# Two copies of q and four of k, maxima turned by pairs, and a written order in an attention and experts kernel

## The chip, the cores and the metric

The kernel runs on the eight cores of one Trainium2 chip, which do not talk to each other. Each core has the engines TensorE (PE, with its weight loads as PEld), VectorE (DVE), ScalarE (ACT), GpSimd (POOL) and a queue for transfers (SP). Every engine works through its own instructions in the order in which they were written and waits on semaphores for the others. The time is device microseconds (us) of the slowest core, one launch.

## The reference

One transformer layer on a batch of 4 x 512 tokens of width 128: causal attention with 16 heads of 8 values and rotary positions, and a router that lets each of 8 experts take the 128 tokens with the highest affinity. Both halves are modulated by a vector per batch entry.

```python
mod = (_silu(L0_c) @ L0_wmod).reshape(L0_c.shape[0], 6, 1, -1)
...
h = _layernorm(x, axis=-1) * (1 + ca) + sa
x = x + ga * _L0_attn_ref(h, ...)      # q, k rotated; softmax(causal(q k^T * SCALE)) v, then Wo
h = _layernorm(x, axis=-1) * (1 + cb) + sb
x = x + gb * _L0_ffn_ref(h, ...)       # affinity = softmax(h gate_w^T); top 128 tokens of each expert
...
h = jax.nn.silu(jnp.einsum('bekd,eid->beki', x_in, w_gate)) * jnp.einsum('bekd,eid->beki', x_in, w_up)
x_e = jnp.einsum('beki,edi->bekd', h, w_down)
out = jnp.zeros_like(x).at[bidx, idx].add(gating[..., None] * x_e)
```

## The kernel before

Two cores share a batch entry: each does the whole attention and routing of its 512 tokens and half of the output columns of the experts. It has three parts: a front (modulation, LayerNorm, projections, rotation), attention with the router behind it, and the experts, one after the other.

**Front.** TensorE first runs nine dummy matmuls on an identity (`warm_up`, L593), two matmuls for the modulation (L602), one more dummy, four transpositions of the normed input (L615) and eight projections (L623): k, k_turned, q and q_turned for the first 256 tokens, then for the last 256. DVE rotates the first half, POOL the second, after ACT has copied it out of PSUM. Eight PSUM banks are handed round in turn: each use of a bank (`USES`) waits until its earlier use is read, and which bank a use gets follows from a list of all uses.

**Sets and units.** The 128 rows of q and k are four groups of 32 rows, and a group has four heads of 8 rows. The heads in the same place of the four groups are a set j. One matmul of a score takes the 32 rows of a group, so four of them, one for each group i, run side by side. So that only one head counts, q is copied four times (`q_sets`), each copy with the rows of one set and zero elsewhere. The largest score of each query is subtracted inside the matmul: it is written into a row of q that the head does not use, and in `k_kinds` (two copies of k) that row is -1. Attention goes through eleven units of a query tile t and some sets: units 0 and 1 are tile 1 with two sets each, unit 2 is tile 0 with all four, units 3 to 6 are tile 2 and units 7 to 10 tile 3, with one set each.

**A unit** runs like this: `first_scores(u)` (L634 and the causal mask, L638) puts scores into four banks; DVE takes the maxima, bank by bank (`take_maxima`, L1025); `turn_maxima(u)` turns them by four matmuls a set, each to 32 rows (L688); DVE adds them into q (`place_maxima`, L1034); `second_scores(u)` (L653) computes the scores again, turned and with the maximum off, into four banks; ACT takes exponentials (L483); POOL masks the diagonal tile (L348, semaphore `masked`); `weigh` (L709) multiplies by v, for units in the groups of `WEIGHED`. TensorE's order is a loop over s: second_scores(s), first_scores(s + 2), turn_maxima(s + 1), weigh, and from `FINISH_AFTER` a step of the router for a group of query tiles (tiles 0 and 1, tile 2, tile 3): heads (L740), normed (L745), project (L750), centred (L755), route (L760). The steps `gates` (L725) and `shift` (L733) compute the gates and the shift of the modulation. DVE and ACT loop over s as well, with their router steps at fixed s; `norm_output` (L1042), `add_residual` and `centre` (L1051 to L1065), `take_logits` and `take_affinity` are DVE's, `soften` (L511) is ACT's. The router steps of the last tile stand behind the loop (`TAIL`).

**Experts.** After a transposition of the residual (L795) and five more dummies, each expert has counting, gathering, gate, up, down and scattering. Nothing of this is touched.

Of the kernel before, what the change touches and what calls it, by code (L numbers as in the profile page):

```python
# [25 lines left out]
H, HD = 16, 8  # L26
# [23 lines left out]
WEIGH_AFTER = {1: 0, 2: 1, 3: 2, 5: 3, 7: 4, 9: 5, 10: 6}  # L50
OUT_OF_GROUP = (0, 3, 5, 7)

FINISH_AFTER = {1: [("gates", 0)], 3: [("shift", 0)], 4: [("heads", 0)], 5: [("normed", 0)], 6: [("project", 0)],
                8: [("centred", 0), ("heads", 1)], 9: [("route", 0), ("normed", 1)], 10: [("project", 1)]}
TAIL = [("heads", 2), ("centred", 1), ("normed", 2), ("route", 1), ("project", 2), ("centred", 2), ("route", 2)]

ROTATING = 8
WARM_UP = (9, 1, 5)
# [5 lines left out]
C_T, GATE, AFTER, QMASK, KSCALE, KSHIFT = 0, 1, 1 + E, 1 + E + T, 1 + E + T + SETS, 3 + E + T + SETS  # L65
SMALL = 5 + E + T + SETS
# [5 lines left out]
def score_uses():  # L72

    order = [("modulation", 0), ("xn", 0), ("xn", 1)]
    order += [(n, half) for half in range(2) for n in ("k", "k_turned", "q", "q_turned")]
    order += [("max", 0, i) for i in range(RT)] + [("v", 0)] + [("max", 1, i) for i in range(RT)] + [("turn", 0)]
    for s in range(N_UNITS):
        order += [("exp", s, i) for i in range(RT)]
        if s + 2 < N_UNITS:
            order += [("max", s + 2, i) for i in range(RT)]  # L80
        if s + 1 < N_UNITS:
            order.append(("turn", s + 1))
        if s in WEIGH_AFTER:
            order.append(("out", WEIGH_AFTER[s]))
        order += FINISH_AFTER.get(s, [])
    return order + TAIL

USES = {}
TOTAL = [0] * ROTATING  # L90
for number, name in enumerate(score_uses()):
    USES[name] = (number % ROTATING, TOTAL[number % ROTATING])
    TOTAL[number % ROTATING] += 1

def constants():
# [14 lines left out]
    for v, rows in enumerate(((16, 24), (0, 8))):  # L111
        replaced = np.isin(row, rows)
        small[:, KSCALE + v] = ~replaced
        small[:, KSHIFT + v] = -1.0 * replaced
# [9 lines left out]
def build(nc, x, small, wmod, attn_w, expert_w, rope, bits, out):  # L124
    with ExitStack() as ctx:
# [303 lines left out]
        def _(act):  # L429
# [97 lines left out]
            for s in range(N_UNITS):  # L527
                if s - 1 in WEIGH_AFTER and s - 1 < N_UNITS - 1:
                    copy_out(WEIGH_AFTER[s - 1])
# [724 lines left out]
```

## Time and profile before

| | |
|---|---|
| median of 2 runs | 134.46 us (133.31 to 135.6) |
| profiled execution | 135.04 us |
| its slowest core (5) | span 133.3 us |
| all cores | spans 131.2 to 133.3 us, granted clock 0.790 to 0.799 |
| busy on core 5 | PE 117.5 us (88%), DVE 78.5 (59%), ACT 53.9 (40%), POOL 33.3 (25%) |

### The profile page before, as it was taken

The numbers are of one execution on the slowest core, as the hardware profiler recorded it, in microseconds if no ns is written. First come the engines' busy times: TensorE is split into PE (matmuls) and PEld (weight loads), VectorE is DVE, ScalarE is ACT, GpSimd is POOL, SyncE is SP. The second block draws the span as 40 slices with busy tenths as digits, with TensorE's granted clock in tenths as the row PEclk, the third lists the DMA queues.
The fourth block names the chain that finished last, engine by engine and source line by source line (L and its number), as shares of the span: only waits on it lengthen the run. The fifth ranks groups of instructions, "written<-read, shape, count | busy, mean of one in ns | idle before, by whom it ended". The sixth has DMA issues, their size and how long they took to land.

```text
span 133.3 us, 4406 instructions; the slowest of 8 cores (131.2 to 133.3 us)
## 1 busy us (share of the span) xinstructions
PE 117.5 (88%) x1805; PEld 95.4 (72%) x1805; DVE 78.5 (59%) x265; ACT 53.9 (40%) x124; POOL 33.3 (25%) x86
## 2 busy tenths in 40 slices
PE   4998988999999999599994634989999999999981
PEld 1566867887877868587874323578899899999960
DVE  5855784676546849709015243676885785877331
ACT  3538464606555146061853337143232431333310
POOL 5403803030901110303206127000302303113110
PEclk9999888888888888866886555688888888888887
DMA  3970000634078835240000000000000000000001
GB/s 85 221 206 0 5 0 7 134 106 163 0 248 183 252 116 169 63 174 0 5 5 0 0 0 0 0 0 5 2 0 5 0 0 5 0 0 5 0 2 39
DMA packets 2611, 7.35 MB, mean 55 GB/s; under 512 B 416, under 2 KB 928, under 8 KB 2592
## 3 DMA queue, kind: packets, MB, share of 16 engines
q1 hardware_dynamic: 2448, 7.07, 18.8%
q8 instruction: 14, 0.23, 0.8%
q10 hardware_dynamic: 144, 0.01, 0.1%
q14 instruction: 5, 0.04, 0.1%
HBM read 6.95 MB, written 0.13 MB: 53 GB/s over the span
## 4 chain that ended last, share of the span: by engine, by line
PE 80%; DVE 8%; ACT 5%; issue 4%; POOL 1%; POOLq 0%; DVEq 0%; ACTq 0%
PE bank L653 12%; PE bank L634 9%; PE bank L709 8%; PE bank L871 8%; PE bank L883 7%; PE bank L843 5%; PE bank L593 5%; PE bank L638 3%; PE bank L688 3%; PE bank L897 3%; PE bank L913 3%; PE bank L810 2%; PE bank L851 2%; ACT probs L483 2%; PE bank L829 1%
## 5 line engine op out<-in xcount | busy, mean ns | idle before, releaser
L1025 DVE TENSOR_REDUCE maxima<-bank 128x1 f32<-128x384 f32 (+3 forms) x44 | 26.1, 636 | 18.0 <-PE bank L638 18.0
L483 ACT ACTIVATE probs<-bank 128x512 f32<-128x512 f32 (+1 forms) x44 | 21.1, 563 | 18.0 <-PE bank L653 18.0
L348 POOL TENSOR_SCALAR_AFFINE_SELECT probs<-probs 128x512 f32<-128x512 f32 x16 | 9.9, 635 | 42.8 <-ACT probs L483 39.5
L653 PE MATMUL bank<-q_sets,k_kinds 32*128 32x128 f32 x320 | 16.6, 321 | 2.5 <-issue 1.4
L653 PEld LDWEIGHTS bank<-q_sets,k_kinds 32*128 32x128 f32 x320 | 14.2, 215 | 4.8 <-issue 2.4
L634 PE MATMUL bank<-k_kinds,q_sets 32*128 32x256 f32 (+3 forms) x128 | 16.5, 534 | 0.5 <-DVE q_sets L1003 0.5
L1139 DVE SCALAR_TENSOR_TENSOR beats<-bank,affinity,later 128x512 bf16<-128x512 f32 (+3 forms) x32 | 15.7, 545 | 1.4 <-PE bank L804 1.4
L709 PE MATMUL bank<-probs,v_sb 128*32 128x128 f32 x320 | 12.8, 317 | 1.8 <-POOL probs L348 1.8
L709 PEld LDWEIGHTS bank<-probs,v_sb 128*32 128x32 f32 x320 | 10.6, 128 | 2.5 <-POOL probs L348 2.0
L871 PE MATMUL bank<-x_exp,weights 128*128 128x128 f32 x64 | 10.8, 321 | 0.0
L566 ACT ACTIVATE x_exp<-bank,modulate 128x128 f32<-128x128 f32 x8 | 3.7, 458 | 17.6 <-PE bank L843 17.6
L883 PE MATMUL bank<-x_exp,weights 128*128 128x128 f32 x64 | 10.7, 320 | 0.0
L883 PEld LDWEIGHTS bank<-x_exp,weights 128*128 128x128 f32 x64 | 9.2, 222 | 1.6 <-issue 1.6
L420 POOL CAST y_parts<-y 128x64 bf16<-128x64 f32 x7 | 1.7, 236 | 34.8 <-DVE y L1185 34.8
L638 PEld LDWEIGHTS bank<-bits_sb 32*128 32x128 bf16 x256 | 7.2, 103 | 3.8 <-issue 2.8
L871 PEld LDWEIGHTS bank<-x_exp,weights 128*128 128x128 f32 x64 | 9.2, 222 | 0.5
L634 PEld LDWEIGHTS bank<-k_kinds,q_sets 32*128 32x128 f32 x128 | 8.1, 214 | 1.9 <-issue 0.9
L1176 DVE TENSOR_TENSOR inner<-bank,silu 128x512 f32<-128x512 f32 (+1 forms) x9 | 5.7, 632 | 5.9 <-PE bank L883 5.9
L583 ACT ACTIVATE silu<-bank 128x512 f32<-128x512 f32 (+1 forms) x9 | 4.9, 550 | 9.0 <-PE bank L871 8.9
L593 PE MATMUL bank<-ident_b 128*128 128x512 bf16 x15 | 6.6, 604 | 2.0 <-POOL ident L307 2.0
L843 PE MATMUL bank<-onehot,xn_parts 128*128 128x128 bf16 x96 | 7.7, 239 | 0.4 <-DVE onehot L1157 0.4
L843 PEld LDWEIGHTS bank<-onehot,xn_parts 128*128 128x128 bf16 x96 | 6.8, 108 | 1.0 <-DVE onehot L1157 0.9
(140 smaller groups left out, 180.9 us busy)
## 6 DMA issues: line engine op xcount, KB each, us to landing
weights<-in_expert_w SPq DMA_DIRECT2D x8, 640.0 KB, 5.0
rope_sb<-in_rope SPq DMA_DIRECT2D x2, 256.0 KB, 5.5
x_sb<-in_x SPq DMA_DIRECT2D x1, 256.0 KB, 3.3
attn_sb<-in_attn_w SPq DMA_DIRECT2D x1, 256.0 KB, 4.6
wmod_sb<-in_wmod SPq DMA_DIRECT2D x1, 256.0 KB, 6.1
wmod_sb<-in_wmod SPq DMA_DIRECT2D x1, 128.0 KB, 3.4
attn_sb<-in_attn_w SPq DMA_DIRECT2D x1, 128.0 KB, 5.2
out_x<-result SPq DMA_DIRECT2D x1, 128.0 KB, 1.7
```

The source lines that it names most:

```text
L348: last = pool.affine_select(out=w, in_=w, compare_op=ALU.is_ge, fill=0.0, base=0, pattern=[[0, RT], [1, 128]], channel_multiplier=-1)
L483: act.activation(probs[:, u % 4, i, 0:width(u)], bank[:, bank_of("exp", u, i), 0:width(u)], ACT.Exp, scale=SCALE).then_inc(free[bank_of("e ...
L593: pe.matmul(bank[:, k, :], ident_b[:, :], ident_b[:, :].unsqueeze(1).to_broadcast([128, T, 128]), start=True, stop=True)
L634: last = pe.matmul(at[:, n, :], q_sets[rt, j, t * 128:(t + 1) * 128], k_kinds[rt, j // 2, 0:128 * (t + 1)], start=(n == 0), stop=False)
L638: last = pe.matmul(at[:, slot, 128 * t + 32 * c:128 * (t + 1)], shifted[rt, 96 - 32 * c:224 - 32 * c], causal[rt, 0:128 - 32 * c], start=F ...
L653: last = pe.matmul(at[:, slot, kt * 128:(kt + 1) * 128], k_kinds[rt, j // 2, kt * 128:(kt + 1) * 128], q_sets[rt, j, t * 128:(t + 1) * 128 ...
L709: last = pe.matmul(bank[rows(i), k, column:column + 128], v_sb[:, kt, SETS * i + j, :], probs[:, u % 4, i, at:at + 128], start=(u == WEIGH ...
L843: last = pe.matmul(bank[:, 2, 0:SLOTS], xn_parts[:, t, n, :], onehot[:, e % 2, t, :], start=(t == 0 and n == 0), stop=(t == T - 1 and n == ...
L871: last = pe.matmul(tiles_of(to)[:, k, :], weights[:, e, k * 128:(k + 1) * 128], x_exp[:, e % 2, :], start=True, stop=True)
L883: last = pe.matmul(tiles_of(to)[:, k, :], weights[:, e, INNER + k * 128:INNER + (k + 1) * 128], x_exp[:, e % 2, :], start=True, stop=True)
L1025: dve.tensor_reduce(maxima[:, u % 2, first:first + 120 * (len(sets) - 1) + 1:120], score_bank("max", u, i), AX.X, ALU.max).then_inc(free[b ...
L1139: last = dve.scalar_tensor_tensor(out=beats[:, e % 2, t, 0:width], in0=bank[:, 0, t * 128:S], scalar=affinity[:, t, e:e + 1], in1=later[:, ...
```

## The change

q is copied twice (`q_pairs`: the rows of sets 0 and 1, and of sets 2 and 3), k four times (`k_sets`: the rows of one set, with -1 in the row where that set's maximum stands in q). On the first half DVE makes the copies of q and ACT those of k; on the second half POOL makes those of q. The maxima of two sets lie in one 128 x 128 tile, which a single transposition turns: `TURNED` has seven groups of one or two units, eight transpositions in all. The order of attention is written out step by step for TensorE, ACT and DVE, and the bank of each use stands in a table. `weigh` goes through the key tiles outside and the sets inside, and waits for the mask only at the last key tile. The nine dummies in front are gone; `finish_warm` puts two dummies ahead of five steps behind attention, between the step's wait for its bank and the step.

```diff
-WARM_UP = (9, 1, 5)
+TURNED = [(1, (0,)), (1, (1,)), (0, (0, 1)), (2, (0,)), (2, (1,)), (3, (0,)), (3, (1,))]
+WARM_UP = (0, 1, 5)
...
+    out:0=7 gates:0=5 exp:2:0=0 exp:2:1=4 exp:2:2=7 exp:2:3=5 max:5:0=6 max:5:1=2
...
+    exp:9:3=7 normed:1=1 route:0=4 exp:10:0=3 exp:10:1=0 exp:10:2=2 exp:10:3=5 out:6=1
+    project:1=3 heads:2=1 centred:1=3 normed:2=1 route:1=3 project:2=1 centred:2=1 route:2=1
...
+    for p in range(2):
+        small[:, QMASK + p] = row // 16 == p
     for j in range(SETS):
-        small[:, QMASK + j] = row // HD == j
...
+        small[:, KSCALE + j] = row // HD == j
+        small[:, KSHIFT + j] = -1.0 * (row == (16 + HD * j) % 32)
...
-            pool.wait_ge(q_ready, 2)
...
+            pool.wait_ge(late_ready, 2)
+            for p in range(2):
+                pool.tensor_scalar(q_pairs[:, p, HALVES[1]], qk[:, 0, HALVES[1]], small_sb[:, QMASK + p:QMASK + p + 1],
+                                   None, ALU.mult).then_inc(late_queries, 1)
...
+            def split_keys(half, ready):
+                for j in range(SETS):
+                    act.activation(k_sets[:, j, HALVES[half]], qk[:, 1, HALVES[half]], ACT.Identity,
+                                   bias=small_sb[:, KSHIFT + j:KSHIFT + j + 1],
+                                   scale=small_sb[:, KSCALE + j:KSCALE + j + 1]).then_inc(ready, 1)
...
-                    last = pe.matmul(at[:, n, :], q_sets[rt, j, t * 128:(t + 1) * 128],
-                                     k_kinds[rt, j // 2, 0:128 * (t + 1)], start=(n == 0), stop=False)
+                    last = pe.matmul(at[:, n, :], q_pairs[rt, j // 2, t * 128:(t + 1) * 128],
+                                     k_sets[rt, j, 0:128 * (t + 1)], start=(n == 0), stop=False)
...
-            def turn_maxima(u):
...
+            def turn_maxima(g, *units):
...
+                t, pairs = TURNED[g]
+                k = bank_of("turn", g)
+                for u in units:
                     for i in range(RT):
-                        last = pe.matmul(bank[rows(i), k, n * 128:(n + 1) * 128],
-                                         maxima[:, u % 2, j * 128 + i * ROWS:j * 128 + (i + 1) * ROWS], ident[:, :],
-                                         start=True, stop=True)
+                        when_read(pe, "max", u, i)
+                when_free(pe, "turn", g)
+                for n, p in enumerate(pairs):
+                    last = pe.transpose(bank[:, k, n * 128:(n + 1) * 128], maxima[:, t, p * 128:(p + 1) * 128], ident[:, :])
...
-                    pe.wait_ge(masked, u + 1)
...
+                    for i in range(RT):
+                        when_read(pe, "exp", u, i)
+                    for kt in range(t + 1):
+                        if kt == t:
+                            pe.wait_ge(masked, u + 1)
+                        for n, j in enumerate(sets):
...
+            def finish_warm(n, name, g):
+
+                when_free(pe, name, g)
+                warm_up(n, bank_of(name, g))
+                finish(name, g)
+
...
-            for s in range(N_UNITS):
-                second_scores(s)
...
+            turn_maxima(0, 0)
+            first_scores(2)
+            second_scores(0, 0)
+            turn_maxima(1, 1)
...
+            first_scores(3)
+            second_scores(1, 1)
+            turn_maxima(2, 2)
+            first_scores(4)
+            weigh(0, (0,))
+            finish("gates", 0)
+            second_scores(2, 2)
+            first_scores(5)
+            turn_maxima(3, 3, 4)
+            weigh(1, (1,))
+            second_scores(3, 3)
+            first_scores(6)
...
+            second_scores(7, 5)
+            first_scores(10)
+            weigh(4, (5, 6))
+            finish("centred", 0)
+            second_scores(8, 5)
+            turn_maxima(6, 9, 10)
...
+            second_scores(10, 6)
+            weigh(6, (9,))
+            finish("project", 1)
+            weigh(6, (10,))
```

DVE between the first residual and the second norm_output, before (L1025 takes a bank's maxima, L1034 places a unit's, L1051 to L1065 are residual and centring, L1042 and L1044 norm_output):

```order
L1051 TENSOR_TENSOR x<-bank,x_sb 128x256
L1058 BN_STATS stats<-x 128x6 x2
L1061 BN_AGGR moments<-stats 128x2 x2
L1063 TENSOR_SCALAR var<-moments 128x2
L1065 TENSOR_SCALAR x_centred<-x,moments 128x128 x2
L1025 TENSOR_REDUCE maxima<-bank 128x1
L1034 TENSOR_TENSOR q_sets<-q_sets,bank 128x128
L1025 TENSOR_REDUCE maxima<-bank 128x1 x4
L1034 TENSOR_TENSOR q_sets<-q_sets,bank 128x128
L1025 TENSOR_REDUCE maxima<-bank 128x1 x3
L1042 RECIPROCAL recip<-bank 128x16
L1044 TENSOR_TENSOR o_norm<-bank,recip 128x128
```

The same place after (L1088 takes, L1096 places, L1113 to L1127 residual and centring, L1104 and L1106 norm_output, L1136 logits); the first row places units 7 and 8:

```order
L1096 TENSOR_TENSOR q_pairs<-q_pairs,bank 128x128
L1088 TENSOR_REDUCE maxima<-bank 128x1 x3
L1113 TENSOR_TENSOR x<-bank,x_sb 128x256
L1120 BN_STATS stats<-x 128x6 x2
L1123 BN_AGGR moments<-stats 128x2 x2
L1125 TENSOR_SCALAR var<-moments 128x2
L1127 TENSOR_SCALAR x_centred<-x,moments 128x128 x2
L1088 TENSOR_REDUCE maxima<-bank 128x1 x4
L1096 TENSOR_TENSOR q_pairs<-q_pairs,bank 128x128
L1104 RECIPROCAL recip<-bank 128x16
L1106 TENSOR_TENSOR o_norm<-bank,recip 128x128
L1136 SCALAR_TENSOR_TENSOR logits<-bank,rstd,logit_shift 128x8 x2
```

The placement of units 7 and 8 moved ahead of the residual, that of units 9 and 10 ahead of norm_output.

TensorE from the last weigh to the end of the router, before:

```order
L709 MATMUL bank<-probs,v_sb 32x128 x16
L740 MATMUL bank<-ident,o_raw 128x128 x2
L755 MATMUL bank<-ident,x_centred 128x128
L745 MATMUL bank<-ident,o_norm 128x128
L760 MATMUL bank<-gate_scaled,x_turned 128x8
L750 MATMUL bank<-wo_gated,o_t 128x128
L755 MATMUL bank<-ident,x_centred 128x128
L760 MATMUL bank<-gate_scaled,x_turned 128x8
```

The same steps after, where L604 are the dummies, and L753, L768, L758, L773 and L763 heads, centred, normed, route and project:

```order
L604 MATMUL bank<-ident_b 128x512 x2
L753 MATMUL bank<-ident,o_raw 128x128 x2
L768 MATMUL bank<-ident,x_centred 128x128
L604 MATMUL bank<-ident_b 128x512 x2
L758 MATMUL bank<-ident,o_norm 128x128
L773 MATMUL bank<-gate_scaled,x_turned 128x8
L604 MATMUL bank<-ident_b 128x512 x2
L763 MATMUL bank<-wo_gated,o_t 128x128
L604 MATMUL bank<-ident_b 128x512 x2
L768 MATMUL bank<-ident,x_centred 128x128
L604 MATMUL bank<-ident_b 128x512 x2
L773 MATMUL bank<-gate_scaled,x_turned 128x8
```

Five pairs of dummies came in, each ahead of a step of the last tile.

ACT from unit 8's exponentials on, before (L483 exponentials, L511 soft-max of the router, L519 and L525 parts of the normed tokens, L491 and L497 copies):

```order
L483 ACTIVATE probs<-bank 128x512 x4
L519 ACTIVATE xn_parts<-x_centred,rstd 128x128 x2
L491 COPY o_raw<-bank 128x128
L497 COPY o_t<-bank 128x128
L483 ACTIVATE probs<-bank 128x512 x2
L511 ACTIVATE soft<-logits,soft 128x8 x2
L483 ACTIVATE probs<-bank 128x512 x2
L525 CAST xn_parts<-xn_rest 128x2x128
L491 COPY o_raw<-bank 128x128
```

The same place after (L487 exponentials, L515 soft-max, L523 and L529 parts, L495 and L501 copies):

```order
L487 ACTIVATE probs<-bank 128x512 x4
L523 ACTIVATE xn_parts<-x_centred,rstd 128x128 x2
L487 ACTIVATE probs<-bank 128x512 x4
L495 COPY o_raw<-bank 128x128
L501 COPY o_t<-bank 128x128
L487 ACTIVATE probs<-bank 128x512 x4
L515 ACTIVATE soft<-logits,soft 128x8 x2
L529 CAST xn_parts<-xn_rest 128x2x128
L495 COPY o_raw<-bank 128x128
```

The soft-max of the first router tiles moved from between the last unit's exponentials to behind them, and the parts of the normed tokens from behind unit 9's to ahead of them.

## Rows read from the trace of the kernel before

**Rows 1.** All cores: span in us and mean granted clock of TensorE.

```profile
core 0: 132.1 us, clock 0.799
...
core 5: 133.3 us, clock 0.790
```

**Rows 2.** The page, chain that ended last (core 5): shares by engine.

```profile
PE 80%; DVE 8%; ACT 5%; issue 4%; POOL 1%; POOLq 0%; DVEq 0%; ACTq 0%
```

**Rows 3.** Windows of core 5: length, busy us (instructions), then PEclk, DMA share, GB/s.

```profile
57.00:60.00 3.00, 3.00 (x53) 2.38 (x47) 0.00 (x0) 2.07 (x4) 0.00 (x0) 0.60 0.40 159
...
72.00:74.00 2.00, 1.73 (x32) 1.18 (x24) 0.00 (x0) 0.20 (x1) 1.29 (x3) 0.50 0.00 0
```

**Rows 4.** Timeline of core 5, front: start, us, instructions, idle before and releaser.

```profile
1.97 4.02 PE L593 MATMUL bank<-ident_b 128*128 128x512 bf16 x9 [1.97 <-POOL ident L307]
...
8.05 3.69 PE L623 MATMUL bank<-h_t,attn_sb 128*128 128x256 f32 x16 [0.26 <-ACT h_t L439]
...
11.38 0.62 DVE L1003 TENSOR_SCALAR q_sets<-qk,small_sb 128x256 f32<-128x256 f32 x2
```

**Rows 5.** Chain of waits, core 5, gate matmuls of one expert: start us, us, what.

```profile
93.78 1.29 PE bank L871 x8
```

**Rows 6.** Chain of waits, core 0, first units.

```profile
12.47 1.27 PE bank L634 x16
...
22.07 0.69 DVE maxima L1025
...
23.24 1.55 PE bank L653 x29
...
26.28 1.19 PE bank L688 x32
...
29.87 1.30 PE bank L653 x30
...
32.15 0.41 PE bank L688 x8
```

**Rows 7.** Timeline of core 0, DVE, the operation that frees the gates' bank.

```profile
30.56 0.29 DVE L1015 TENSOR_TENSOR gate_floor<-bank,gate_floor 128x129 f32<-128x129 f32 x1
```

**Rows 8.** Chain of waits, core 0, units 3 to 9.

```profile
39.95 0.68 PE bank L740 x4
...
41.87 1.29 PE bank L634 x7
...
44.01 0.40 PE bank L688 x8
...
47.44 1.05 PE bank L634 x8
...
48.65 0.40 PE bank L688 x8
...
49.80 1.71 PE bank L653 x30
...
51.51 1.01 PE bank L634 x5
...
53.25 0.40 PE bank L688 x8
...
55.23 1.07 issue
...
60.29 0.52 PE bank L653 x4
...
62.80 0.40 PE bank L688 x8
```

**Rows 9.** Chain of waits, core 0, from the last exponentials on.

```profile
67.44 1.08 ACT probs L483 x2
...
69.08 0.98 ACT probs L483 x2
...
70.91 1.30 PE bank L709 x32
```

More of the change, by code:

```diff
@@ L58 @@
 ROTATING = 8
-WARM_UP = (9, 1, 5)
+WARM_UP = (0, 1, 5)
 PIECES = [((0, IT, 3, 4),)] * (E - 1) + [((0, IT // 2, 3, 4), (IT // 2, IT, 0, 2))]
 EXPERT_WIDTH = 2 * INNER + IT * HALF
-C_T, GATE, AFTER, QMASK, KSCALE, KSHIFT = 0, 1, 1 + E, 1 + E + T, 1 + E + T + SETS, 3 + E + T + SETS
-SMALL = 5 + E + T + SETS
+C_T, GATE, AFTER, QMASK, KSCALE, KSHIFT = 0, 1, 1 + E, 1 + E + T, 3 + E + T, 3 + E + T + SETS
+SMALL = 3 + E + T + 2 * SETS
 SHIFTED, CAUSAL, SLOT = 0, 224, 352
 BITS = 352 + SLOTS
[L72 to L76, printed above, removed]
-    for s in range(N_UNITS):
[L78 to L86, printed above, removed]
@@ L96, in constants, with bank_uses @@
+"""
+def bank_uses():
+    uses, total = {}, [0] * ROTATING
+    for line in BANKS.split("\n"):
+        for entry in line.split():
+            name, k = entry.split("=")
+            name = tuple(int(part) if part.isdigit() else part for part in name.split(":"))
+            k = int(k)
+            uses[name] = (k, total[k])
+            total[k] += 1
+    return uses, total
+USES, TOTAL = bank_uses()
 def constants():
@@ L702, in weigh @@
                     t, sets = UNITS[u]
[L703 to L706 removed]
+                    for i in range(RT):
+                        when_read(pe, "exp", u, i)
[3 more added lines that the diff above has]
+                        for n, j in enumerate(sets):
+                            column = (j // 2 - pairs) * 128
                             for i in range(RT):
@@ new lines, in _ @@
+            second_scores(2, 2)
[4 more added lines that the diff above has]
+            first_scores(6)
+            weigh(2, (2,))
+            finish("shift", 0)
+            second_scores(4, 3)
+            first_scores(7)
+            turn_maxima(4, 5, 6)
+            finish("heads", 0)
+            second_scores(5, 4)
+            first_scores(8)
+            weigh(3, (3, 4))
+            finish("normed", 0)
+            second_scores(6, 4)
@@ new lines, in _ @@
+            first_scores(9)
+            turn_maxima(5, 7, 8)
+            finish("project", 0)
+            second_scores(7, 5)
[4 more added lines that the diff above has]
+            turn_maxima(6, 9, 10)
+            finish("heads", 1)
+            weigh(5, (7,))
+            second_scores(9, 6)
+            weigh(5, (8,))
+            finish("normed", 1)
+            finish("route", 0)
+            second_scores(10, 6)
@@ L791, in turn_halves @@
+            weigh(6, (9,))
+            finish("project", 1)
+            weigh(6, (10,))
+            finish_warm(2, "heads", 2)
+            finish("centred", 1)
+            finish_warm(2, "normed", 2)
+            finish("route", 1)
+            finish_warm(2, "project", 2)
+            finish_warm(2, "centred", 2)
+            finish_warm(2, "route", 2)
             def turn_halves():
```

237 lines of the change are left out of this document (109 added, 128 removed).

## The prediction

> **What bounds the kernel now.** I read the cores first, then the share of the chain of waits by engine, then that chain in order of time, the timeline at its joints, and the granted clock by windows. The slowest core is core 5; core 0 is 1.2 us shorter [rows 1]. TensorE carries most of the chain on it [rows 2], so what TensorE does or waits for between the first score matmul and the first expert is what the change can move; the experts behind it (44 us) keep their code. Core 5 is the longer one mainly because its granted clock stood at the lower level, 1.2 GHz (0.50), for part of 57 to 60 us, after it had waited for DVE; it stands there again behind attention, where TensorE waits most of the time [rows 3]. I therefore lay the sum out on core 0, which is free of that fall, and add what sets the slowest core at the end. The profiled execution took 135.04 us, 1.74 more than its longest span, and lies 0.6 above the median of the runs, 134.46. About 2% is what a measurement of this kernel tells from no change.
>
> **Front: no dummies.** Nine matmuls of 512 columns took 4.02 us, 0.447 each, which is the lower clock; the projections behind them, 16 passes of 256 float32 columns, took 3.69 us, 0.231 each [rows 4]. An expert's eight passes of 128 such columns take 1.29 at a granted 0.81 [rows 5], so 256 columns would take 0.32 there and 0.26 at 1.00: the projections run at the upper clock, and a slow pass would take about what a dummy takes. Without the dummies nothing heavy stands ahead of the projections: four one-column passes, one dummy, four transpositions. They start no earlier, since LayerNorm and h_t set their start. Bounds: all fast, 0; all slow, 16 x 0.447 = 7.15, so +3.46. The second half of the projections stands in TensorE's queue ahead of the first scores, so such a delay reaches them whole, but for the 0.5 us they wait for DVE today. Before, TensorE worked on dummies from 1.97 and was at the upper level at 8.05; now it starts some 3 us later and lightly. I take the change halfway through the projections, +1.7 less that wait, **+1.2** to the first scores.
> The Trainium skill ("TensorE: Matmul & The Clock Gate", Part 1, the clock gate) has the slow clock as the default, which activity lifts; that speaks against taking the dummies out. It also puts the whole ramp below 1% of a usual span, which here would be under 1.3 us; the rows allow up to 3.46.
>
> **q in two, k in four.** DVE's two masked copies took 0.62 together and both were waited for [rows 4]; now the first is enough, -0.3, which is hidden when the projections are late. ACT makes four copies of k instead of two of k and two of q, as many as before; POOL gets two new operations on the late half of q. Neither is waited for before first_scores(3), 8 us after the first scores, so I cost them at nothing; if that cover were gone, two POOL operations would cost one to two of its other steps. The number and the shapes of score matmuls are unchanged.
>
> **Turning the maxima.** Sixteen sets took four float32 matmuls each: 0.40 for a unit with one set (44.01 to 44.41), 1.19 for the four of unit 2 [rows 6, 8]. Now there are eight transpositions; the nearest rows are the four of the heads, 0.68, so 0.17 each [rows 8]. In the last eight units that is 8 x 0.40 less 4 x 0.17, **-2.5**; in unit 2, 1.19 less 0.34, -0.85.
> The skill's same page (Terms, the entry on xbus) calls transposition mode four times as fast for float32. By it a transposition would cost an estimated quarter of a float32 matmul; with the 0.10 of a 32-column-wide matmul here the saving would hardly grow. The row with 0.17 decides.
>
> **The order, first stretch** (first scores at 12.47 to the end of second_scores(2) at 31.17 on core 0, 18.7 us) [rows 6]. TensorE stopped twice for DVE; the row at 22.07 and the matmuls at 23.24 show one stop, 1.2 with the turn in it. Now first_scores(2) and (3) stand in those gaps: -2 x 1.0, and -0.85 from unit 2. What comes in: first_scores(4), 0.98 (31.17 to 32.15), moves here from the next stretch; first_scores(3) and (4) must wait for banks that DVE is still reading, at 0.69 a reading about 0.7 and 0.8; and second_scores(2) writes one of its banks (bank 5) where the gates stood. DVE freed the gates' bank at 30.85, 0.98 after TensorE had finished them at 29.87 [rows 6, 7]; that becomes a stop of 1.0. With 0.1 to 0.2 for each new hand-over I get **+0.5**, though a piece of the next stretch is then already done.
>
> **Second stretch** (31.17 to 67.44, 36.3 us). Here the rows show how long a piece takes with and without waits. first_scores of tile 3 takes 1.21 free (47.44 to 48.65) and 2.14 (41.87 to 44.01) and 1.74 (51.51 to 53.25) where DVE is at heads or the residual: 0.93 + 0.53. second_scores of 32 passes takes 1.30 free (29.87), 1.71 (49.80 to 51.51) and 2.51 (60.29 to 62.80): 0.41 + 1.21. One open wait of 1.07 at 55.23 stands ahead of second_scores(8), behind residual and centring on DVE [rows 6, 8]. Together 4.15. The new order places the maxima of units 7 and 8 before the residual, and of 9 and 10 before norm_output(1), so these go. In their place come shorter waits for single banks: laid out by 0.69 a bank on DVE and 0.54 on ACT (half of the first row of [rows 9]), first_scores(5), (7), (8) and (10) wait 0.2 to 0.45 each, and the others 0.1 or so, 2.2 in all. So -0.98 - 2.5 - 4.15 + 2.2 = **-5.4**.
>
> **End of attention** (67.44 to DVE's norm_output(2)) [rows 9]. ACT broke off the last exponentials for the soft-max of the first router tiles (68.52 to 69.08); now that stands behind them: -0.56. TensorE then waited for POOL's mask, from the last exponential at 70.06 to 70.91; now only the last key tile of weigh waits for it, -0.75. Then finish_warm: each step's dummies stand *behind* its wait for the bank. For heads(2), normed(2) and route(2) that bank is the one whose reader the step waits for anyway, so the two dummies do not fill the wait, they follow it: 2 x 0.27 at the granted 0.81 (0.447 x 0.50 / 0.81), 2 x 0.447 at the lower. For heads +0.5. If the clock stays up, weigh (1.30, part of it at 0.50) and the heads lose 0.3. **-1.1**.
>
> **Router tail.** normed(2) and route(2) pay the same 0.55 to 0.89; project(2)'s pair stands beside the logits on DVE, centred(2)'s beside the statistics, and both are hidden unless DVE is quicker than in this trace. Against that stand 0.2 to 0.4 where the clock holds up. Bounds +0.5 and +1.8; **+1.0**.
>
> **Sum on core 0.** +1.2 + 0.5 - 5.4 - 1.1 + 1.0 = -3.8: 132.1 becomes 128.3. The slowest of eight adds a later clock change in the front (0.6) and the spread between cores that have no fall (0.3): 129.2. With 1.74 outside the span, **130.9 us**, 3.1% below the profiled execution and 2.6% below the median.
>
> **Rivals.** *The front is free* (the clock is up by the projections): for it, they hold the 0.3 of q and start as before; against it, nothing else heavy precedes them. -1.8 -0.3 and somewhat less in the tail: 128.5. *The front is all slow*: 16 slow passes and the first score matmuls too, +1.7 beyond mine and about 1.0 behind it: 133.6. The skill's page named above, with the slow clock as the default, is on this rival's side. *The waits come back*: the waits were DVE's and ACT's, which do the same maxima and exponentials, and three quarters of the 4.15 return at other banks; for it, all eight banks are still taken; against it, ahead of second_scores(8) TensorE waited for a placement that DVE had queued behind other work, not for want of DVE's time: +3, 133.9. *Slower*: the clock stays at 0.50 through the first stretch. For it: that stretch now holds stops of 0.7, 0.8 and 1.0, no dummies went before, and core 5 fell to 0.50 after one stop. Against: core 0 stopped 1.07 and did not fall. Some 15 of the 18.7 us are TensorE's; at 0.50 instead of 0.81 they cost 1.6 times as much, +9: 139. From 10 us at the lower level on (6.1 us of work, 0.62 of it added) it eats the gain.
>
> **How the numbers follow.** Forecast 0.50 (128.9 to 132.4), free front 0.17, slow front 0.15, returned waits 0.11, slow clock 0.07. Faster by over 2% means below 131.8: 0.42 of the forecast, the free front and a little: 0.61. Slower, above 137.1: 0.06. Between: 0.33. The range goes from 127.2 (free front, waits a little shorter) to 134.2 (returned waits), leaving out the slow clock and the ends.
>
> **What would show it.** Projections of 0.23 to 0.45 a pass, first scores at 13 to 14.5 us; a stop of about 1 us ahead of second_scores(2) that ends with the gates' bank; second_scores(8) without the open wait; eight turns of under 0.25; weigh of unit 10 starting within 0.2 of the last exponential; pairs of dummies on the chain ahead of heads, normed and route. Wrong if the projections are all fast or all slow, if the stretch from second_scores(2) to second_scores(10) is not near 31 us, or if the clock falls inside it.

## The result and the profile after

The changed kernel takes **122.84 us**, the median of 11 runs (122.33 to 123.89), against 135.40 for the kernel before on the same chips (10 runs, 133.31 to 136.35): a ratio of 0.908, 95% interval 0.904 to 0.911. In many runs of the kernel before, and of the kernels with nine dummies below, some pairs of cores escape the granted 0.81, but the slowest core, which sets the time, stands near it in every one. The forecast was 130.9, in a range of 127.2 to 134.2: the time fell by more than three times as much as forecast, and the prediction is wrong.

The cores of the changed kernel stand at granted clocks near 1, where those of before stood near 0.80 [rows 1]. Two of its eight cores (span in us, mean granted clock):

```profile
core 1: 118.4 us, clock 0.986
...
core 4: 119.9 us, clock 0.955
```

The profiled execution took 122.08 us, 2.2 more than its longest span. TensorE carries less of the chain of waits than before, 72% on the core of the page (span 119.7) against 80% [rows 2]:

```profile
PE 72%; DVE 12%; ACT 6%; issue 4%; DMA 3%; POOL 1%; DVEq 0%; ACTq 0%
```

**The clock** is where most of the time came from. Windows of core 0 before (length, then busy time and instructions of PE, PEld, DVE, ACT and POOL, then the granted clock, DMA share, GB/s): the clock is granted in full during the projections, and stands at 0.81 in the first stretch of scores and in the experts.

```profile
8.00:12.00 4.00, 3.69 (x16) 2.96 (x16) 2.70 (x8) 2.18 (x7) 0.00 (x0) 1.00 0.35 129
...
14.00:20.00 6.00, 5.41 (x121) 4.49 (x110) 5.40 (x9) 3.55 (x9) 2.60 (x4) 0.81 0.01 3
90.00:110.00 20.00, 20.00 (x265) 18.54 (x265) 14.80 (x64) 5.86 (x11) 3.71 (x14) 0.81 0.01 2
```

The same columns for core 4 after, its slowest core. It is granted 1.00 in the first stretch and in the experts, and stands at the lower level, 0.50, in two places: from about 31 to 37 us, of which one row is shown, and behind attention, 75.0 to 78.5 us [rows 3 has the falls of before]. The column has 1.00 from the start on in every trace, also while passes took the time of the lower level; for the front the durations decide, below.

```profile
8.00:12.00 4.00, 4.00 (x14) 3.38 (x15) 2.17 (x6) 1.37 (x3) 0.00 (x0) 1.00 0.27 96
...
20.00:28.00 8.00, 7.88 (x148) 6.08 (x141) 4.59 (x10) 4.39 (x9) 2.45 (x4) 1.00 0.26 87
...
32.00:35.00 3.00, 3.00 (x55) 2.39 (x47) 1.88 (x5) 0.51 (x2) 2.33 (x4) 0.50 0.02 7
...
74.00:78.00 4.00, 3.11 (x11) 1.58 (x12) 2.14 (x9) 1.82 (x4) 1.32 (x6) 0.62 0.00 0
...
90.00:110.00 20.00, 20.00 (x305) 18.55 (x302) 16.71 (x76) 7.16 (x14) 4.72 (x17) 1.00 0.01 2
```

No core of this execution goes to the level of 0.81. The experts became shorter with their code unchanged: the eight gate matmuls of one expert, 1.29 before [rows 5], take 1.10 (last line of the chain of core 1 below).

**The front.** Timeline of core 4, TensorE: the sixteen passes of the projections, without dummies ahead, and the first scores.

```profile
7.96 4.77 PE L634 MATMUL bank<-h_t,attn_sb 128*128 128x256 f32 x16 [0.16 <-ACT h_t L451]
12.84 1.15 PE L645 MATMUL bank<-k_sets,q_pairs 32*128 32x256 f32 x16
```

The projections took 4.77 us here and 6.05 on core 1, against 3.69 [rows 4]: 0.30 and 0.38 a pass, against 0.23. The first scores started between 12.84 and 14.74 us on the eight cores, 13.45 in the mean, against 12.26 in the mean before (12.47 on core 0 [rows 6]).

**The gates' bank.** Chain of waits on core 4: behind the gates' matmuls TensorE waits for DVE, up to the row that frees the gates' bank [rows 7 has it before].

```profile
28.43 0.02 issue
...
29.11 0.30 DVE gate_floor L1071
```

Timeline of core 4 there: second_scores(2) starts when that row lets it, 1.03 us after the gates' last matmul ended at 28.43. TensorE stands idle for 0.62 of that, as six matmuls for other banks still run.

```profile
29.46 1.15 PE L663 MATMUL bank<-q_pairs,k_sets 32*128 32x128 f32 x26 [0.62 <-DVE gate_floor L1071]
```

Core 4 is granted 0.50 from about 31 to 37 us, behind this stop. All eight cores stop for 0.61 or 0.62; five of them fall.

**From the turns to the experts.** Chain of waits on core 1, which doesn't fall to 0.50 near 31 us. L700 are turns, L663 second scores, L722 weigh, L604 dummies, L939 gate matmuls of an expert.

```profile
18.16 0.30 PE bank L700
...
21.80 0.26 PE bank L700
...
48.62 0.69 DVE maxima L1088
49.31 0.20 DVE q_pairs L1096
...
54.60 1.10 PE bank L663 x32
55.70 0.26 PE bank L700
...
61.09 2.07 ACT probs L487 x4
...
63.30 1.17 PE bank L722 x32
...
64.81 0.61 PE bank L604 x2
...
65.68 0.27 DVE recip L1104
...
66.32 0.60 PE bank L604 x2
...
81.21 1.10 PE bank L939 x8
```

A turn takes 0.30 or 0.26 where four matmuls took 0.40 [rows 8]; second_scores(8) at 54.60 follows without the open wait of before; at 48.62 and 49.31, and once before in the same way, the chain runs through DVE, which reads maxima and then places others; weigh starts 0.14 behind the last exponential; and pairs of dummies stand on the chain, 0.61 and 0.60.

### The profile page after: what moved, and what is told of

Read it like the earlier page. It is cut to its first block, busy times and chain, and to the rows that moved or that the text cites. A ratio compares the mean times of both kernels' runs of the same rounds, so it can differ in the third digit from the quotient of the medians.

```text
span 119.7 us, 4145 instructions; the slowest of 8 cores (118.4 to 119.9 us)
## 1 busy us (share of the span) xinstructions
PE 103.9 (87%) x1686; PEld 83.3 (70%) x1686; DVE 76.1 (64%) x261; ACT 53.3 (44%) x122; POOL 35.6 (30%) x88
## 4 chain that ended last, share of the span: by engine, by line
PE 72%; DVE 12%; ACT 6%; issue 4%; DMA 3%; POOL 1%; DVEq 0%; ACTq 0%
PE bank L645 9%; PE bank L663 9%; PE bank L722 8%; PE bank L939 7%; PE bank L927 6%; PE bank L899 4%; PE bank L634 4%; DVE maxima L1088 4%; PE bank L649 4%; PE bank L604 3%; DMA x_sb<-in_x 3%; PE bank L953 3%; ACT probs L487 3%; PE bank L969 3%; PE bank L885 2%
## 5 line engine op out<-in xcount | busy, mean ns | idle before, releaser
L1088 DVE TENSOR_REDUCE maxima<-bank 128x1 f32<-128x384 f32 (+3 forms) x44 | 25.6, 634 | 9.5 <-PE bank L649 9.4
L487 ACT ACTIVATE probs<-bank 128x512 f32<-128x512 f32 (+1 forms) x44 | 21.0, 565 | 13.5 <-PE bank L663 13.5
L645 PE MATMUL bank<-k_sets,q_pairs 32*128 32x256 f32 (+3 forms) x128 | 17.4, 475 | 0.2
L663 PE MATMUL bank<-q_pairs,k_sets 32*128 32x128 f32 x320 | 13.0, 285 | 1.3 <-DVE q_pairs L1096 0.7
L663 PEld LDWEIGHTS bank<-q_pairs,k_sets 32*128 32x128 f32 x320 | 10.8, 186 | 2.7 <-DVE q_pairs L1096 1.1
L722 PE MATMUL bank<-probs,v_sb 128*32 128x128 f32 x320 | 11.2, 285 | 0.9 <-ACT probs L487 0.9
L645 PEld LDWEIGHTS bank<-k_sets,q_pairs 32*128 32x128 f32 x128 | 8.7, 188 | 3.3 <-DVE maxima L1088 1.2
L722 PEld LDWEIGHTS bank<-probs,v_sb 128*32 128x32 f32 x320 | 8.6, 114 | 2.1 <-issue 1.3
L927 PE MATMUL bank<-x_exp,weights 128*128 128x128 f32 x64 | 9.2, 287 | 0.0
L939 PE MATMUL bank<-x_exp,weights 128*128 128x128 f32 x64 | 9.1, 286 | 0.0
L939 PEld LDWEIGHTS bank<-x_exp,weights 128*128 128x128 f32 x64 | 7.7, 191 | 1.4 <-issue 1.4
L649 PE MATMUL bank<-bits_sb 32*128 32x64 bf16 (+3 forms) x256 | 8.5, 199 | 0.0
L927 PEld LDWEIGHTS bank<-x_exp,weights 128*128 128x128 f32 x64 | 7.7, 191 | 0.5
L604 PE MATMUL bank<-ident_b 128*128 128x512 bf16 x16 | 6.0, 475 | 2.0 <-DVE o_norm L1106 0.6
L899 PE MATMUL bank<-onehot,xn_parts 128*128 128x128 bf16 x96 | 6.9, 223 | 0.1
```

Of the source, the lines that this page charges most:

```text
L487: act.activation(probs[:, u % 4, i, 0:width(u)], bank[:, bank_of("exp", u, i), 0:width(u)], ACT.Exp, scale=SCALE).then_inc(free[bank_of("e ...
L604: pe.matmul(bank[:, k, :], ident_b[:, :], ident_b[:, :].unsqueeze(1).to_broadcast([128, T, 128]), start=True, stop=True)
L645: last = pe.matmul(at[:, n, :], q_pairs[rt, j // 2, t * 128:(t + 1) * 128], k_sets[rt, j, 0:128 * (t + 1)], start=(n == 0), stop=False)
L649: last = pe.matmul(at[:, slot, 128 * t + 32 * c:128 * (t + 1)], shifted[rt, 96 - 32 * c:224 - 32 * c], causal[rt, 0:128 - 32 * c], start=F ...
L663: last = pe.matmul(at[:, slot, kt * 128:(kt + 1) * 128], k_sets[rt, j, kt * 128:(kt + 1) * 128], q_pairs[rt, j // 2, t * 128:(t + 1) * 128 ...
L722: last = pe.matmul(bank[rows(i), k, column:column + 128], v_sb[:, kt, SETS * i + j, :], probs[:, u % 4, i, at:at + 128], start=(u == WEIGH ...
```

## The experiments

Two theories of the missing time stood against each other. One says that the written order and the turns gave it: that the waits they removed were dearer than I took them for. The other says that the order gave about what was forecast, and that the granted clock gave the rest, because the nine dummies in front are gone. Each kernel was timed beside the kernel before on the same chip; the medians are over all its runs.

**The dummies back in the changed kernel.**

```diff
-WARM_UP = (0, 1, 5)
+WARM_UP = (9, 1, 5)
```

> The changed kernel with the nine dummies in front again, nothing else. Theory A (what stands ahead of the first scores in the front, dummies and fast projections on all cores at once, brings the granted clock to 0.81 from about 12.5 us to the end): granted clock about 0.80 as a mean, experts at 5.0 us each instead of 4.6, time 128 to 131. Rival B (the leaner attention is what keeps the clock at 1.00; the dummies have no part in it): mean clock stays above 0.95, first scores 0.5 to 1.5 us earlier, time 121.5 to 122.8.

131.46 us (131.1 to 134.05); before, 134.06. Nine matmuls that come earlier than anything they could delay cost 8.6 us net, two thirds of what the change brought. The profile has cores of both kinds:

```profile
core 0: 128.8 us, clock 0.812
...
core 4: 116.7 us, clock 0.971
```

All eight ran their projections in 3.69 us and began the first scores at 11.74 to 12.28, 11.92 in the mean; cores 0 to 3 are at 0.81 from 12.0 to 12.8 us on, cores 4 to 7 never. So the dummies do two things: they bring the first scores forward by 1.5 us (13.45 without them, in the mean), and they bring 0.81. In this one execution the same program took 116.7 to 118.0 us on the four cores without 0.81 and 128.2 to 129.5 on the four with it, some 11 us more. The run also gives the order at the clock of before. Chain of waits on its core 0:

```profile
11.77 1.27 PE bank L645 x16
...
30.20 1.35 PE bank L663 x26
31.55 1.05 PE bank L645 x5
...
33.22 0.29 PE bank L700
33.51 1.19 PE bank L722 x32
...
64.47 2.07 ACT probs L487 x4
...
69.32 0.27 DVE recip L1104
...
77.98 0.69 PE bank L851 x2
```

The last exponentials start at 64.47 instead of 67.44, DVE's norm_output at 69.32, the transposition of the residual at 77.98; the working by stretches stands below.

**The dummies out of the kernel before.**

```diff
-WARM_UP = (9, 1, 5)
+WARM_UP = (0, 1, 5)
```

> The kernel before without its nine dummies in front, nothing else. Theory A: granted clock at 1.00 through attention and experts except where TensorE idles, experts at 4.6 us each, time 125 to 128 against some 135. Rival B: 0.81 from the first scores on as before, and a slower front: 135.5 to 137.

127.23 us (125.35 to 128.06), 6.8 less than the kernel before beside it: one number, and more than half of the change. No core is at 0.81 in any of its four runs; two cores of the profiled one, the longest and the shortest:

```profile
core 1: 125.7 us, clock 0.927
...
core 3: 121.1 us, clock 0.958
```

It stays 4.4 us behind the changed kernel. Part of that lies behind attention, where its cores stand at 0.50 for 10 to 13.7 us (the fall begins at 66 to 71 us), those of the changed kernel for 3.4 to 6.8; the rest should be the order and the turns, which this pair of runs doesn't take apart.

**Dummies that multiply zeros.**

```diff
+        zeros_b = sb("zeros_b", [128, 128], BF16)
...
+            pool.memset(zeros_b[:, :], 0.0).then_inc(zeros_ready, 1)
...
-            warm_up(WARM_UP[0])
+            pe.wait_ge(zeros_ready, 1)
+            warm_up(WARM_UP[0], 0, zeros_b)
```

with nine of them.

> The changed kernel with the nine dummies in front again, but on a tile of zeros instead of the identity. Theory A1 (the projections on all cores at the upper clock at the same time are what sets off 0.81; the dummies only bring the clock up for them): as with the identity, projections at 0.23 a pass, 0.81 from about 12.5 us on at least one die, 130 to 132. Theory A2 (the dummies' own products set it off): projections at 0.23 a pass, first scores at 11.7 to 12.3, granted 1.00 behind them, 121.3 to 122.5.

132.85 us (132.55 to 133.13), all eight cores of the profiled run between 0.796 and 0.814. It is not what the dummies multiply.

**Four dummies.**

```diff
-WARM_UP = (0, 1, 5)
+WARM_UP = (4, 1, 5)
```

> The changed kernel with four dummies in front instead of none or nine. Theory A1: the clock rises on some cores ahead of the projections and on others inside them, so that the first scores start between 11.7 and 14 us; if fast projections of single cores are not enough for 0.81, 121.5 to 123, if they are, 130 to 132 in some runs. Theory A2 (each dummy counts): 0.81 in at least some of the runs.

122.48 us (121.48 to 122.89; ratio 0.909, 0.901 to 0.917), as without any. Timeline of its core 4: the dummies stand in front, and the projections are as slow as with none.

```profile
1.97 1.89 PE L604 MATMUL bank<-ident_b 128*128 128x512 bf16 x4 [1.97 <-POOL ident L315]
...
7.96 6.19 PE L634 MATMUL bank<-h_t,attn_sb 128*128 128x256 f32 x16 [0.16 <-ACT h_t L451]
```

So nine dummies make the projections fast on every core and four on none, and 0.81 goes with the first.

**A pause between projections and scores.** Two kernels with nine dummies make TensorE wait ahead of first_scores(0) until POOL has written its first, or second, rotated tile. If what stands ahead of the scores brings 0.81, it comes all the same; if the dense scores do, it comes when they start, or not at all. The longer pause waits for 2 instead of 1.

```diff
+            pe.wait_ge(late_ready, 1)
             first_scores(0)
```

> The changed kernel with the nine dummies back, and TensorE waiting ahead of first_scores(0) for POOL's first rotated tile of the late half, which in the dummies-only run was written at 14.6 us; so the first scores start near 14.7 instead of 11.75 us, and projections run at the upper clock as there. Theory P (projections at the upper clock on all cores bring 0.81): 0.81 still sets in near 12.5 us or holds from the first scores on, and the time is 131.5 plus the pause less what it hides, 133 to 134.5. Theory S (0.81 needs the dense scores to start straight behind the projections with no pause, on all cores together): with 2.9 us of pause no core goes to 0.81, spans 119 to 121, time 121 to 123. A mixed result, some pairs of cores at 0.81, would say that the pause only lowers the chance.

137.03 us (136.23 to 137.22); before, 135.32.

> The same with TensorE waiting for POOL's second tile, so the first scores start near 16.9 us, 5.1 us behind the projections' end. Theory P: 0.81 as without a pause, time 135 to 137. Theory S: none, time 123 to 125. If 0.81 comes here at the start of the scores, about 17 us, it is the common start of dense work at any clock that brings it, and the kernel without dummies would have to be told apart by its lower clock at the start alone.

139.65 us (138.82 to 141.11). The theory of the scores is out, and that of the projections stands, though both times are above what I expected of it: the clock fell to 0.50 in or just behind the pause and stayed there 3.4 to 6.8 us. Windows of core 0 in the longer pause: TensorE works on projections up to 11.5 us, does nothing from 12.8 to 16 and is granted 0.81 in that stretch; then 0.50, then 0.81 again.

```profile
8.00:12.00 4.00, 3.50 (x16) 2.73 (x15) 2.91 (x8) 2.32 (x6) 0.00 (x0) 1.00 0.28 103
...
12.80:16.00 3.20, 0.00 (x0) 0.00 (x0) 0.00 (x0) 0.28 (x2) 3.10 (x5) 0.81 0.00 0
17.60:20.00 2.40, 2.40 (x50) 2.01 (x43) 0.32 (x1) 0.00 (x0) 1.12 (x2) 0.50 0.00 0
24.00:30.00 6.00, 5.98 (x150) 4.98 (x150) 5.27 (x10) 2.24 (x5) 0.00 (x0) 0.81 0.02 4
```

Core 4 of the same run, with projections as fast (3.69), has no 0.81 when it works again:

```profile
24.00:30.00 6.00, 5.89 (x182) 5.22 (x181) 5.28 (x11) 2.67 (x6) 0.67 (x2) 1.00 0.01 4
```

On cores 0 to 3 of both kernels 0.81 sets in at 12.0 to 12.8 us, as without a pause, with no score matmul begun: what went before it was the dummies and the projections at the upper clock. No run has fast projections without the nine dummies, so the two are not told apart.

**The gates later.** The gates' matmuls and DVE's part of them move behind weigh(2), into a bank that nobody waits for.

```diff
-            finish("gates", 0)
             second_scores(2, 2)
...
             weigh(2, (2,))
-            finish("shift", 0)
+            finish("gates", 0)
...
             turn_maxima(4, 5, 6)
+            finish("shift", 0)
```

> The changed kernel with the gates' matmuls behind weigh of unit 2 (and shift behind the fourth turn), DVE's work on the gates behind the maxima of unit 6. Theory: second_scores(2) stops about 1.1 us for the gates' bank and the next first_scores 0.3 for maxima that DVE takes behind the gates; both go, and with them the fall of the clock to 0.50 near 31 us on five cores: 1.0 to 2.5 us faster, 120.3 to 121.8, mean clock 0.98 on all cores. Rival: DVE is the bound in that stretch, and its 1.3 us of gates come back as a wait a few units later: within 0.5 us of 122.8.

120.63 us (119.5 to 120.88), 2.2 less. Timeline of core 3: second_scores(2) follows weigh(0) with no idle time, and no core is at 0.50 near 31 us.

```profile
27.38 1.08 PE L722 MATMUL bank<-probs,v_sb 128*32 128x128 f32 x32
28.39 1.50 PE L663 MATMUL bank<-q_pairs,k_sets 32*128 32x128 f32 x30
```

From the first scores to the last exponentials its core 0 takes 46.1 us (13.35 to 59.46), against 47.1 on core 1 of the changed kernel, which has the stop but not the fall: the stop was worth 1.0. The rest of the 2.2 fits the fall of the clock that is gone from the slowest cores.

**All waits for the mask ahead of weigh.**

```diff
+                    pe.wait_ge(masked, u + 1)
                     for kt in range(t + 1):
-                        if kt == t:
-                            pe.wait_ge(masked, u + 1)
```

> The changed kernel with weigh waiting for POOL's mask before its first key tile, as before the change; the rest of its loop stays. If the wait for the mask was worth the 0.75 of the prediction's term: 123.4 to 123.8, and weigh of the last unit starts 0.8 later behind the last exponential. If other weighs wait for masks as well: up to 125. If nothing: within 0.3 of 122.8.

124.31 us (123.79 to 124.65; ratio 0.924, 0.917 to 0.930), +1.5. Timeline of core 1, the last weigh, first as changed and then in this run:

```profile
63.30 1.13 PE L722 MATMUL bank<-probs,v_sb 128*32 128x128 f32 x32 [0.72 <-ACT probs L487]
```

```profile
64.71 1.08 PE L721 MATMUL bank<-probs,v_sb 128*32 128x128 f32 x32 [1.65 <-POOL probs L360]
```

The wait for the last mask grew from 0.72 to 1.65, by 0.93, where the prediction had 0.75; this weigh starts 1.41 later, so 0.48 was lost in units before, whose waits I had not counted.

**Turns by plain matmuls.**

```diff
-                    last = pe.transpose(bank[...], maxima[...], ident[:, :])
+                    last = pe.matmul(bank[...], maxima[...], ident[:, :], start=True, stop=True)
```

> The changed kernel with its eight transpositions of the maxima done as plain float32 matmuls on the identity (128 x 128), the rest alike. It prices the mode alone. The prediction took 0.17 for a transposition against 0.10 for each 32-column matmul before. If the mode is what saves, each turn grows by 0.1 to 0.2 us, on the chain in all eight: +0.8 to +1.6, time 123.6 to 124.4. If fewer instructions save and the mode hardly matters, within 0.4 of 122.84.

124.46 us (123.87 to 133.82, 6 runs), +1.6. Chain of waits on its core 1, one of the turns:

```profile
33.82 0.42 PE bank L700 x2
```

0.42 where the transposition took 0.26: against a plain matmul of the same size the mode saves 0.16 a turn, 1.3 in eight. (The kernel before turned by smaller matmuls; what it gained against those stands below.) The span of core 1, which has no fall of the clock near 31 us in either kernel, grew by 0.9 (119.3 against 118.4). The Trainium skill ("TensorE: Matmul & The Clock Gate", Terms, the entry on xbus) has transposition mode four times as fast for float32; on the chain here it is 0.26 of 0.42, 1.6 times, and the measurement decides. The records show one weight load of 0.138 for a transposition and two of 0.189 for a float32 matmul. One of the six runs, 133.82, has cores 0 and 1 at 0.807 and 0.816, with no dummies in front: leaving them out makes 0.81 rare, not impossible. That run has no profile, so how fast its projections were isn't known.

**No pairs of dummies behind attention.** All five `finish_warm` become `finish`.

> The changed kernel without the five pairs of dummies in the router tail. If the pairs ahead of heads, normed and route stand on the chain (0.61 each in the trace) and hold no clock that matters: 1.5 to 1.9 us faster, 121.0 to 121.4. If they keep the clock up in the tail and that pays for them: within 0.5 us of 122.8, with the clock at 0.50 from about 66 us on and steps of the tail 0.1 to 0.3 longer each.

121.31 us (121.08 to 121.62), -1.5. The pairs cost more than the clock that they hold up gives back.

**Gates late and no pairs**, both edits together.

> Late gates and the plain tail in one kernel. If the two gains are of different stretches and simply add (2.2 and 1.5 as measured): 119.0 to 119.3. If the clock, which the late gates kept up, falls earlier in a tail without dummies: 119.5 to 120.5.

119.45 us (119.35 to 119.59; ratio to the kernel before 0.888, 0.882 to 0.893). The two gains, 2.2 and 1.5, add up to within 0.3. Its cores fall to 0.50 already at 65 to 68 us.

**The same, with the pairs of project(2) and centred(2) alone.**

```diff
-            finish("project", 2)
-            finish("centred", 2)
+            finish_warm(2, "project", 2)
+            finish_warm(2, "centred", 2)
```

> The changed kernel with the gates taken late (as in the late-gates run) and, of the five pairs of dummies behind attention, only those ahead of project(2) and centred(2), which the prediction took to be hidden. If they are hidden and hold up the clock in the tail, it beats the 119.45 of gates late and all pairs gone, by up to 0.5: 119.0. If each pair costs its 0.6 us on the chain as the others do, 120.0 to 120.6. Equal to 119.45 within 0.2 says that they are hidden and bring nothing.

119.31 us (119.05 to 119.93): equal. From the residual on DVE to centred(2) 1.27 us pass on core 0 with the pair (66.85 to 68.12) and without (66.58 to 67.85): hidden, as the prediction had it, and bringing nothing, as the clock falls to 0.50 between 65 and 71 us either way. These two versions beat both kernels, the changed one by 3.4 and 3.5 us.

## Why the prediction was wrong, point by point

The stretches on undisturbed cores, in us: core 0 before, core 0 of the changed kernel with the nine dummies (both at 0.81 through attention; behind it before falls to 0.50 at 72 us, the other at 77), core 1 of the changed kernel (1.00 up to 74 us). The order's share is the second column less the first, the clock's and the front's the third less the second.

| stretch | before | dummies back | after | forecast, after less before | measured |
|---|---|---|---|---|---|
| to the first scores | 12.47 | 11.77 | 14.01 | +1.2 | +1.5 |
| to the last exponentials | 54.97 | 52.70 | 47.08 | -4.9 | -7.9 |
| to norm_output(2) | 5.91 | 4.85 | 4.59 | -1.1 | -1.3 |
| to the residual's transposition | 8.46 | 8.66 | 8.35 | +1.0 | -0.1 |
| to the end | 50.3 | 50.8 | 44.4 | 0 | -5.9 |
| span | 132.1 | 128.8 | 118.4 | -3.8 | -13.7 |

**The step that failed is the front.** I asked of the nine dummies only what the projections lose without them, bounded it between 0 and +3.46, and took the granted 0.81 of every stretch behind as given ("the experts behind it keep their code"). Measured, the first scores came +1.5 later on core 1 and +1.2 in the mean of the cores, as taken, and at 12.8 to 14.7 us for a forecast of 13 to 14.5. But the dummies also brought 0.81 from about 12.4 us to the end: with the faster front set against it, that cost 8.6 us in the changed kernel and 6.8 in the one before. The rows showed projections at the upper clock and experts at 0.81, and the prediction never asks what lies between. No rival let the clock go up, so the range could not hold it.

At 0.81 the changed kernel takes 131.46, within the range, and its core 0 is 3.3 shorter than before for a forecast of 3.8. That nearness is in part luck, as the terms below miss in both directions: attention saves 2.3 where 4.9 was forecast, while the first scores come 0.7 earlier instead of 1.2 later, as the dummies are back, and the tail costs 0.2 instead of 1.0.

The Trainium skill ("TensorE: Matmul & The Clock Gate", Part 1, the peak-current limiter) has a whole die go to 13/16 of the clock soon after a third core on it starts dense matmuls, and stay there while the load lasts. The traces agree in the level, and in that it lasts, for the cores of the kernels with nine dummies that go to 0.81 (from about 12.4 us to the end, but for falls to 0.50). They differ without the dummies: eight cores at 1.00 through the experts, 20.00 us of TensorE's busy time in the 20 from 90 to 110. They differ also in what goes down together: in one run with zero dummies cores 0 and 1 are at 0.954 and 0.985 while 2 and 3, and 4 to 7, are at 0.797 to 0.823.

**First stretch, +0.5.** At equal clock it is +1.1 (11.77 to 31.55, 19.8 against 18.7). The terms that the prediction lists come to +0.6 before its 0.1 to 0.2 for each hand-over, so its own sum was set too low here. The stop of 1.0 for the gates' bank came as said. The rival of a slow clock in this stretch came true in part: five of the eight cores fell to 0.50 behind that stop, four of them for 3.4 us and core 4 for 6.8, and not for the whole stretch. From second_scores(2) to second_scores(5) core 4 takes 13.76 (29.46 to 43.22) and core 1, without a fall, 11.22: the fall cost it 2.5, and the other four 1.3 to 1.4. Their spans show less of it, as those five had begun the scores earlier.

**Turning, -2.5 and -0.85.** A single turn takes 0.29 at 0.81, not 0.17, which was a mean over four transpositions in a row: 8 x 0.40 less 4 x 0.29 is -2.0, and in unit 2, where the two took 0.43, -0.76. But weigh takes longer on the chain: its 224 matmuls in the second stretch take 7.44 before and 8.25 with the dummies back. For unit 3's turn and weigh(1), together 1.45 before (0.41 [rows 6] and the row here), the run with dummies has 1.48 (0.29 and 1.19).

```profile
32.55 1.05 PE bank L709 x32
```

In that place the turns saved nothing; of the -2.5, about -1.2 is left. In the timelines weigh starts 0.19 before the old turn ends and 0.07 before the new one does, so part of the old turns had been hidden.

**Second stretch, -5.4.** At equal clock it is -3.4 (31.55 to 64.47, 32.9 against 36.3): mis-sized by 2.0. About 1.3 of it is the turns with weigh, above. The rest is in the 2.2 for new waits. second_scores takes 1.03 to 1.38 everywhere, free of waits as said. But first_scores(5), (7), (8) and (10), which were to wait 0.2 to 0.45 each for single banks, take 1.67, 2.13, 2.10 and 2.19 where free ones take 0.96 (tile 2) and 1.21 (tile 3): 0.7 to 1.0 each, 3.5 in all. The banks were still being read by ACT and DVE. Some 0.5 came back in other steps.

The two places where the chain runs through DVE, ahead of second_scores(5) and second_scores(7), look like stops of 1.05 and are not. Timeline of core 0 of the run with dummies, the first of them:

```profile
41.38 0.36 PE L700 MATMUL bank<-ident,maxima 128*128 128x128 f32 x1
...
41.48 0.69 DVE L1088 TENSOR_REDUCE maxima<-bank 128x1 f32<-128x512 f32 x1 [2.73 <-PE bank L649]
...
42.51 1.11 PE L663 MATMUL bank<-q_pairs,k_sets 32*128 32x128 f32 x24 [0.25 <-DVE q_pairs L1096]
```

DVE had been idle for 2.73, so the turn was not held up by the maxima of units 5 and 6; it stands behind first_scores(7) in the order of TensorE. DVE takes the first bank of unit 7 (512 columns), which stands ahead of the placement in its written order, and only then places. TensorE does the turn and heads meanwhile, and is idle for 0.25.

**End of attention, -1.1**: -1.06 with the dummies back. The rows answer step by step: soften out of the exponentials (2.07 in one piece), weigh 0.14 behind, the heads' pair on the chain, 0.70 at 0.81. What the last mask takes if it isn't deferred is 0.93, for 0.75.

**Router tail, +1.0**: +0.2 with the dummies back. The pairs of normed(2) and route(2) do stand on the chain, 2 x 0.70, and those of project and centred are hidden, both as said. But I let the clock that holds up give back 0.2 to 0.4; it stood at 0.81 in this stretch, where before it stood at 0.50. On core 0 before, normed(2) with the route of the tile ahead took 0.80 (74.08 to 74.87) and route(2) 0.58; with the pairs ahead they took 0.3 and 0.16, and that and centred(2), 0.46 to 0.34, come to about 1.

**Copies of q and k, 0**: on the chain only q's show, as forecast. The 0.3 that one copy less was to save shows where the projections are fast: from their start to the first scores 4.20 us pass on core 0 before and 3.94 with the dummies back.

**What stays open.** That the nine dummies bring 0.81 is shown, in both kernels. In the profiled executions it goes with fast projections: of the 40 cores of five kernels that ran them in 3.69, 28 went to 0.81 at 12 to 13.8 us; of the 72 cores of nine kernels that took 4.5 to 6.5, none. Why is not shown. In the slower kernels the projections rise in speed at another moment on each core, so the cores also start their scores up to 2 us apart; whether the work of dummies and projections together, the speed of the projections, or that eight cores begin them at once is what counts was not tried, nor what lets 12 of the 40 escape. Nor is it known why the experts, as dense and at 1.00, do not bring 0.81.

## What to carry to other kernels

Before costing waits, ask whether the granted clock of the whole program depends on what is edited: dummies that warm TensorE ahead of dense work on all eight cores cost 8.6 us of 131 here, and the way to know is to run with and without. An instruction's duration on the chain is not what leaving it out saves: turns that became 0.12 shorter gave nothing where weigh followed, as the old ones had been partly hidden. Dummies placed behind a wait follow it and don't fill it: three of five pairs lay on the chain, and leaving all out gave 1.5 us.

## What the runs showed of the hardware

The granted clock went to 0.81 at 12.0 to 12.8 us on cores whose TensorE had been idle since 11.5 to 12 us (the two pauses), and in every run it did so pair by pair of cores, not die by die. A core whose TensorE stands idle for 0.6 us near 29 us may be at 0.50 from 31 us for 3.4 to 6.8 us (five of eight cores), though it works again from 29.5 us on; the three that didn't fall had the same stop 0.4 to 1.9 us later, and with the stop gone, none fell. And four dummies of 0.47 us, over at 3.9 us, change nothing in the projections from 8 us on, where nine, over at 6 us, make them 1.1 to 2.6 us shorter.
